# Two stacked LSTM layers: fourteen upper cells by seven block products with sums of weights, and the program written out

**Trace summary.** How to read it: one execution, slowest core, us unless ns; L and a number is a source line. 1 busy time by engine, 2 the same in 40 slices (tenths; PEclk the granted TensorE clock), 3 DMA queues, 4 the chain that set the end, 5 groups by cost and what they waited for, 6 DMA issues and landing times.

```text
span 1082.6 us, 14274 instructions
## 1 busy us (share of the span) xinstructions
PE 1062.0 (98%) x4905; PEld 509.7 (47%) x4905; DVE 724.6 (67%) x1155; ACT 517.2 (48%) x757; POOL 318.4 (29%) x353
## 2 busy tenths in 40 slices
PE   8699999999999999999999999999999999999998
PEld 6444444444445444444445444444444544444445
DVE  5489966666767866556867865567676775666554
ACT  3466444444555544434564544345554544444433
POOL 7650055524430055542440035552450000000000
PEclk9799999999999999999999999999999999999999
DMA  9310100000101100000010010000010110000001
GB/s 264 74 19 9 31 3 3 2 1 2 31 2 40 25 10 2 2 2 1 5 29 36 5 33 2 3 2 2 2 32 1 40 30 1 1 0 1 1 1 39
DMA packets 32082, 21.26 MB, mean 20 GB/s; under 512 B 19629, under 2 KB 25865, under 8 KB 32019
## 3 DMA queue, kind: packets, MB, share of 16 engines
q1 hardware_dynamic: 21223, 19.25, 6.2%
q0 software_dynamic: 9984, 1.12, 2.9%
q10 hardware_dynamic: 812, 0.07, 0.1%
HBM read 9.92 MB, written 4.19 MB: 13 GB/s over the span
## 4 chain that ended last, share of the span: by engine, by line
PE 96%; issue 1%; DVE 1%; ACT 1%; another core or an unknown queue 0%; DVEq 0%; ACTq 0%; POOL 0%; POOLq 0%
PE acc L1547 53%; PE acc L1538 29%; PE acc L1532 5%; PE aux L1774 2%; PE acc L1361 2%; PE aux L1449 1%; PE acc L1605 1%; PE acc L1614 1%; PE aux L1482 1%; PE aux L1374 0%; PE aux L1663 0%; PE aux L1488 0%; PE aux L1462 0%; ACT gates L849 0%; PE aux L1622 0%
## 5 line engine op out<-in xcount | busy, mean ns | idle before, releaser
L1547 PE MATMUL acc<-h_part,wh 128*128 128x512 f16 (+1 forms) x2640 | 644.2, 380 | 0.0
L1547 PEld LDWEIGHTS acc<-h_part,wh 128*128 128x128 f16 x2640 | 240.3, 98 | 314.6 <-issue 55.4
L1538 PE MATMUL acc<-h_part,wh 128*128 128x512 f16 (+1 forms) x1440 | 346.8, 379 | 0.5 <-DVE gates L1160 0.5
L849 ACT ACTIVATE gates<-acc,gate_bias,unscale 128x512 f32<-128x512 f32 x246 | 189.5, 777 | 305.1 <-PE acc L1547 261.8
L849 ACT ACTIVATE gates<-gates,gate_bias,unscale 128x512 f32<-128x512 f32 x242 | 190.1, 811 | 143.9 <-DVE gates L1160 129.2
L1538 PEld LDWEIGHTS acc<-h_part,wh 128*128 128x128 f16 x1440 | 139.9, 98 | 171.8 <-issue 6.8
L666 POOL DMA_INDIRECT feat<-in_L_rec_region_tbl,region_idx x160 | 158.8, 993 | 170.6 <-PE acc L1547 129.8
L1160 DVE TENSOR_TENSOR gates<-acc,emb_gates 128x512 f32<-128x512 f32 x239 | 160.3, 687 | 51.1 <-PE acc L1547 45.2
L666 POOL DMA_INDIRECT feat<-in_L_rec_poi_tbl,poi_idx x120 | 115.5, 963 | 109.1 <-PE acc L1547 89.6
L1532 PE MATMUL acc<-x_in,wx 96*128 96x512 f32 (+1 forms) x239 | 133.6, 565 | 0.3 <-issue 0.2
L1207 DVE TENSOR_TENSOR h_full<-gates,tanh_c 128x512 f32<-128x512 f32 x120 | 82.6, 688 | 73.6 <-ACT tanh_c L856 70.1
(11 more groups left out here) (185 smaller groups left out, 428.0 us busy)
## 6 DMA issues: line engine op xcount, KB each, us to landing
out<-y SPq DMA_DIRECT2D x16, 256.0 KB, 2.1
x_in<-conv_hi SPq DMA_DIRECT2D x56, 64.0 KB, 2.0
feat<-in_L_rec_region_tbl,region_idx POOLq DMA_INDIRECT x160
w<-in_L_rec_W SPq DMA_DIRECT2D x4, 512.0 KB, 5.2
w_nat<-in_L_rec_Whh SPq DMA_DIRECT2D x2, 1024.0 KB, 9.6
w<-in_L_rec_W SPq DMA_DIRECT2D x1, 2048.0 KB
feat<-in_L_rec_poi_tbl,poi_idx POOLq DMA_INDIRECT x120
x_in<-conv_lo SPq DMA_DIRECT2D x28, 64.0 KB, 2.0
```

What stands on the lines that cost most here:

```text
L849: nc.scalar.activation(gates[layer][:, j, g, :], source, ACT.Tanh if g == GATE_G else ACT.Sigmoid, bias=gate_bias[:, layer, m:m + 1], scal ...
L1538: mm = nc.tensor.matmul(bank, wh[:, 1, a, c, rows], h_part[0][:, s.write_slot, b, c, :], start=(c == 0 and a == b == HI), stop=(s.first an ...
L1547: mm = nc.tensor.matmul(bank, wh[:, own_w, a, c, rows], h_part[layer][:, s.read_slot, b, c, :], start=False, stop=(c == HK - 1 and a == LO))
```

**Starting point.**

| what | before |
|---|---|
| time, median of 3 runs (lowest to highest) | 1076.36 us (1075.54 to 1076.51) |
| the profiled execution: own time, span | 1084.42 us, 1082.6 us |
| mean granted TensorE clock | 0.992 of full speed |
| TensorE busy | 1062.0 us, 98% of the span, 4905 matmuls |
| VectorE busy | 724.6 us, 67%, 1155 instructions |
| ScalarE busy | 517.2 us, 48%, 757 instructions |
| GpSimd busy | 318.4 us, 29%, 353 instructions |
| chain of work that ended last | TensorE 96%, issue 1%, VectorE 1%, ScalarE 1% |
| TensorE's waits, all named ones together | 16 us; the longest 4.8 us, for ScalarE's `feat_t` in the opening |

**Computes.**

```python
def step(carry, xt):
    h, c = carry
    g = xt @ Wih.T + h @ Whh.T + bias          # 1024 gates: i, f, g, o of 256 each
    i, f, gg, o = jnp.split(g, 4, axis=-1)
    c = sigmoid(f) * c + sigmoid(i) * tanh(gg)
    h = sigmoid(o) * tanh(c)
    return (h, c), h
h = _lstm_layer(x, Wih0, Whh0, bih0, bhh0)     # lower layer
h = _lstm_layer(h, Wih1, Whh1, bih1, bhh1)     # upper layer
last = h[:, -1, :]
y = ((last @ W1 + b1) @ W2 + b2) @ W3 + b3
```

**Change tried.** Fourteen upper cells (steps 4 and 5 of the first batch, 2 to 5 of the others) are computed as two-by-two block products by Winograd's form of Strassen's method: the weights are split by output half `j` and input half `c`, the samples into two halves of 256 columns, and seven products of blocks stand for eight. Each product covers both sources (lower `h` and own `h`), three fp16 parts and two gates, 12 matmuls of 256 columns; there are two pairs of gates, so 14 products. The four sums of weight blocks (`w_form`) are made once by VectorE in two upper cells of the first batch; the four sums of blocks of `h` (`t_full`, then a high part by ScalarE and a low part by VectorE) are made in each cell that feeds a fast one. Products that several outputs share are added up in PSUM, copied by ScalarE and added by VectorE. In these cells and the lower cells between them, `c`, `h` and their parts are made for both halves at once (1024 columns), and the high part of `h` is cast by ScalarE, where VectorE did it before. `tanh(c)` goes into the place of gate i. Row scales are shared by the two output halves. All loops over batches and steps are written out.

```diff
@@ stages
-        with eng.Fori(0, steps - 6) as u:
-            ...
-            yield "cell", Cell(0, t, (tile + 8, half + 2, rec + 2, half + 2), bank, (1, tile), ...)
-            yield "cell", Cell(1, None, (tile, half, rec, rec + 2), bank, (0, tile + 16), slots=(even, odd))
+        first_fast = FIRST_OF_ALL if isinstance(n, int) and n == 0 else FIRST7
+        for t in range(FIRST7, first_fast):
+            ...
+            before.fill = t - FIRST7
+            ...
+        low = lower(first_fast + 1, None, before)
+        yield low
+        first = fast(first_fast)
+        yield "upper", first, low[1]
+        if first_fast == FIRST7:
+            for t in range(FIRST7 + 1, last_t - 2):
+                tail = fast(t - 1)
+                low = lower(t + 1, tail)
+                ...
+                yield low
+                yield "upper", fast(t), low[1]
+        low = lower(last_t - 1, fast(last_t - 3))
+        yield low
+        ...
+        end = fast(last_t - 2)
+        yield "upper", end, low[1]
+        low = lower(last_t, end)
+        yield low
+        yield "rest", low[1]
 ...
-    with eng.Fori(0, nbatch - 1) as n:
+    yield from body(0, True)
+    for n in range(1, nbatch - 1):
         yield from body(n, True)
     yield from body(nbatch - 1, False)
@@ ScalarE
+            def lower_acts(s, tail, plain_tail):
+                ...
+                if tail is not None:
+                    act.wait_ge(part_sum, sums + 4)
+                    quarter(tail, 0, GATE_F, RIGHT, gates[1][:, 0, GATE_F, RIGHT], count=True)
+                    act.wait_ge(part_acc, steps + 14)
+                    quarter(tail, 1, GATE_F, LEFT, half_bank(A2, 0), count=True)
+                    quarter(tail, 0, GATE_O, RIGHT, gates[1][:, 0, GATE_O, RIGHT], count=True)
+                    quarter(tail, 1, GATE_O, LEFT, half_bank(A2, 1), count=True)
+                gate_act0(s, 0, GATE_I)
+                if tail is not None:
+                    tanh_both(tail)
+                gate_act0(s, 0, GATE_G)
+                gate_act0(s, 0, GATE_F)
+                if tail is not None:
+                    put_h_hi(tail)
+                ...
+                    put_t_hi(forms)
+                gate_act0(s, 0, GATE_O)
+                for g in s.gates:
+                    gate_act0(s, 1, g)
+
+            def upper_acts(s, low):
+                steps, sums = s.fast * STEPS7, s.fast * ADDS7
+                act.wait_ge(h_done[1], ahead + s.half)
+                for bank, source, step in ((B1, A1, 1), (B2, A2, 2)):
+                    act.wait_ge(part_acc, steps + step)
+                    nc.scalar.copy(bank, source).then_inc(part_copy, 1)
+                for bank, pair, step in ((B1, (GATE_I, GATE_G), 3), (B2, (GATE_F, GATE_O), 4)):
+                    act.wait_ge(part_acc, steps + step)
+                    for a, g in enumerate(pair):
+                        quarter(s, 0, g, LEFT, half_bank(bank, a))
+                tanh_both(low)
+                act.wait_ge(part_acc, steps + 5)
+                nc.scalar.copy(gates[1][:, 1, PAIR_A, RIGHT], gate_pair(E1)).then_inc(part_copy, 1)
+                act.wait_ge(part_acc, steps + 6)
+                nc.scalar.copy(gates[1][:, 0, PAIR_A, RIGHT], gate_pair(A1)).then_inc(part_copy, 1)
+                put_h_hi(low)
+                act.wait_ge(part_acc, steps + 7)
+                nc.scalar.copy(gates[1][:, 1, PAIR_B, RIGHT], gate_pair(E2)).then_inc(part_copy, 1)
+                if low.forms is not None:
+                    put_t_hi(low)
+                act.wait_ge(part_acc, steps + 9)
+                nc.scalar.copy(gates[1][:, 0, PAIR_B, RIGHT], gate_pair(A2)).then_inc(part_copy, 1)
+                ...
@@ VectorE
+            def t_forms(s):
+                ...
+                nc.vector.tensor_tensor(t_full[:, 0:2, :], h4[:, 1:4:2, :], h4[:, 0:2, :], ALU.subtract)...
+                nc.vector.tensor_tensor(t_full[:, 2, :], h4[:, 3, :], t_full[:, 0, :], ALU.subtract)...
+                nc.vector.tensor_tensor(t_full[:, 3, :], h4[:, 2, :], t_full[:, 2, :], ALU.subtract)...
+            def lower(s, tail, plain_tail):
+                if tail is not None:
+                    both_fc(tail)
+                    add_embeddings(s, *places[0])
+                    both_c(tail)
+                    add_embeddings(s, *places[1])
+                    add_embeddings(s, *places[2])
+                    both_h(tail)
+                    if tail.forms is not None:
+                        t_forms(tail)
+                    both_lo(tail)
+                    add_embeddings(s, *places[3])
+                    add_embeddings(s, *places[4])
+                    if tail.forms is not None:
+                        t_low(tail)
+                    for place in places[5:]:
+                        add_embeddings(s, *place)
+                ...
+            def upper(s, low):
+                both_ig(low)
+                both_fc(low)
+                both_c(low)
+                both_h(low)
+                if low.forms is not None:
+                    t_forms(low)
+                both_lo(low)
+                part_sums(s, 0)
+                if low.forms is not None:
+                    t_low(low)
+                for k in range(1, ADDS7):
+                    part_sums(s, k)
+                both_ig(s)
@@ TensorE
+            def fast_cell(s, low):
+                ...
+                def product(bank, pair, left, right, opens, tiles=0):
+                    for a, g in enumerate(pair):
+                        cols = slice(a * HALF, (a + 1) * HALF)
+                        for layer in range(2):
+                            for w, x in ((HI, HI), (HI, LO), (LO, HI)):
+                                mm = nc.tensor.matmul(bank[:, cols], weights(left, layer, w, g),
+                                                      moving(right, layer, x), ...)
+                    ...
+                    mm.then_inc(part_acc, 1)
+                ...
+                pe.wait_ge(h_done[0], s.half + HK)
+                pe.wait_ge(h_done[1], s.half + ahead)
+                ...
+                product(A1, FIRST_PAIR, A11, B11, True, 1)
+                product(A2, SECOND_PAIR, A11, B11, True)
+                pe.wait_ge(part_copy, copies + 1)
+                product(B1, FIRST_PAIR, A12, B21, False, 1)
+                pe.wait_ge(part_copy, copies + 2)
+                product(B2, SECOND_PAIR, A12, B21, False)
+                pe.wait_ge(gate_sum, low.tile + 7)
+                pe.wait_ge(t_done[0], s.fast + 1)
+                pe.wait_ge(t_done[1], s.fast + 1)
+                pe.wait_ge(forms_ready, 2 * FORMS)
+                product(E1, FIRST_PAIR, S1, T1, True, 1)
+                product(A1, FIRST_PAIR, S2, T2, False)
+                pe.wait_ge(gate_sum, low.tile + 8)
+                product(E2, SECOND_PAIR, S1, T1, True, 1)
+                pe.wait_ge(part_copy, copies + 3)
+                product(E1, FIRST_PAIR, S4, B22, False)
+                product(A2, SECOND_PAIR, S2, T2, False, 1)
+                pe.wait_ge(part_copy, copies + 4)
+                product(A1, FIRST_PAIR, S3, T3, False)
+                pe.wait_ge(part_copy, copies + 6)
+                product(A2, SECOND_PAIR, S3, T3, False, 1)
+                pe.wait_ge(part_sum, sums + 2)
+                product(A1, FIRST_PAIR, A22, T4, False)
+                pe.wait_ge(part_copy, copies + 5)
+                product(E2, SECOND_PAIR, S4, B22, False, 2)
+                pe.wait_ge(part_sum, sums + 3)
+                product(A2, SECOND_PAIR, A22, T4, False)
```

More of the change, by code:

```diff
@@ L25 @@
 EXP_LEAST = 121 * EXP_ONE
-SCALE_FROM = (127 + 14 + 127) * EXP_ONE
-UNSCALE_BY = 14 * EXP_ONE
+SCALE_FROM = (127 + 12 + 127) * EXP_ONE
+UNSCALE_BY = 12 * EXP_ONE
 PAIR = 2
@@ L43 @@
 BIAS_AT = 64
+FORMS = 4
+STEPS7 = 14
+COPIES7 = 6
+ADDS7 = 4
+FIRST7, LAST7 = 2, 5
+UNITS7 = LAST7 - FIRST7 + 1
+FIRST_OF_ALL = 4
+PAIR_A = slice(0, 4, 2)
+PAIR_B = slice(1, 4, 2)
 SPREAD_ORDER = (1, 2, 3, 0, 0, 1)
@@ L60, in __init__ @@
         self.sums_head = False
+        self.fast = None
+        self.forms = None
+        self.forms_of = None
+        self.opens7 = False
+        self.fill = None
         self.spread = False
@@ L101, in counts, with fast @@
         return self.tile(t), self.halves + 2 * t, rec, (self.halves if layer == 0 else self.recs) + 2 * t
+    def fast(self, t):
+        return self.batch * UNITS7 + (t - FIRST_OF_ALL)
 def plain(v):
@@ L128, in early_cells @@
     bank = 14 % 4
-    return (make_cell(base, 1, 0, bank, (0, base.tile(2)), last_t),
-            make_cell(base, 0, 2, (bank + 6) % 4, (1, base.tile(1)), last_t),
-            make_cell(base, 1, 1, (bank + 6) % 4, (0, base.tile(3)), last_t))
+    upper, lower, upper_next = (make_cell(base, 1, 0, bank, (0, base.tile(2)), last_t),
+                                make_cell(base, 0, 2, (bank + 6) % 4, (1, base.tile(1)), last_t),
```

(192 more changed lines are left out.)

147 lines of the change are left out of this document (123 added, 24 removed).

**Forecast.** The prediction took TensorE, busy for 98% of the span, to set the time. From 1076 us it took 31 for fewer columns, added 10 for waits and 1 for weight sums: 1056 us, range 1047 to 1070.

**After the run.** Run time went down by 2.6%.

The changed kernel takes 1047.89 us (median of four runs, 1047.56 to 1048.03) against 1076.11 us before (four runs, 1075.54 to 1076.51): 28.2 us less, a ratio of 0.9738 with a 95% interval of 0.9721 to 0.9755.

A forecast was written before the change was run, and what follows sets the result against it.

The forecast's parts named there:

- A product of twelve matmuls of 256 columns takes 1.32 us and a fast cell 18.5 us: TensorE in the fourteen fast upper cells: 18.5 us each against 20.7 for a plain one, saving 31 us in all.
- TensorE waits 0.7 us a cell, 10 us in all: Fast cells: TensorE waits for the copy of A1 into B1, queued behind the last lower gates, and elsewhere; 10 us added.
- similar points: Other places, not named, where TensorE would wait as for the A1 copy; included in 0.7 us a cell, 10 us altogether.
- ScalarE and VectorE fit at some 85%, but barely: Pair of fast upper and lower cell, 30.7 us on TensorE: ScalarE about 25 us of work, VectorE about 26.
- `h` of a fast cell is split some 9 us into the next lower cell: Lower cell after a fast cell: h is split about 9 us into its 12.2 us, early enough for TensorE.
- The weight sums cost 1 to 2 us in the first batch: Sums of weight blocks in two cells of the first batch: another 1 to 2 us, entered in the sum as 1.
- Writing the loops out moves nothing: Loops over batches and steps: they cost TensorE nothing that its waits show, so writing them out changes no time.
- The way in which it could have ended slower: Longer ScalarE-VectorE hand-overs: each fast cell waits 3 us instead of 0.7, ending near 1087 us; chance of slower 0.10.

**Why the prediction was right in its direction, and too careful in its sum.**

The main cause of the measured 28.2 us is TensorE: it set the pace before and still does, and each of fourteen upper cells streams 43,008 columns where it streamed 49,152. With two of the fourteen products done twice, so that a cell streams 49,152 columns again and all the rest stays changed, the kernel took 1080.1 us against 1076.0 before; with only the loops of the kernel before written out it took 1075.2. So the columns carry the gain, and neither the written-out program nor the other engines' new division of work gives any that could be shown. With a plain cell's columns the new form costs 4 us, for its narrower matmuls and its weight sums.

Point by point:

- *A product of twelve matmuls of 256 columns takes 1.32 us and a fast cell 18.5 us, 2.2 us less than a plain one and 31 us over fourteen.* Held, a little better than that. A fast cell of 168 such matmuls shows 1.31 us a product. From the start of its first matmul to that of the next cell a cell without waits is 18.26 us, a plain one 20.53. The lower cell behind it is 12.41 us in place of 12.51, and that belongs to the same saving: its first matmul is recorded some 28 ns after the start of the upper cell's last one, which now has 256 columns in place of 512. A pair saves 2.37 us, 33.2 over fourteen. The Trainium skill ("TensorE: Matmul & The Clock Gate", section "Back-to-back issue gap") gives N/2.4 + 2.5 ns from one matmul to the next at the full clock, as the gap of an isolated one: 216 ns for 512 columns and 109 ns for 256. The trace agrees, with 1.295 us for six of 512 and 1.31 for twelve of 256, though here they stand in a stream. The same section of the Trainium skill has streams with weight loads at about 131 ns for 512 columns; the trace has 216 in such a stream, and the measurement decides.
- *TensorE waits 0.7 us a cell, 10 us in all, where the first product's copy from its bank A1 to bank B1 queues behind the last lower gates, and at similar points.* This is the term that was mis-sized. The place was right: this copy, on ScalarE behind the last lower gates, releases the third product. But the cells show 0.2 us of it in most fast cells and 0.8 at the end of the first three batches, where the next batch's features and embeddings are put through ScalarE ahead of it, and none in the first fast cell of the later batches: 4.3 us over fourteen cells. The "similar points" had no wait. With that copy alone put one gate earlier the kernel took 1043.5 us, 4.4 less, and of the waits 0.1 us was left in three cells.
- *ScalarE and VectorE fit at some 85%, but barely.* In a pair of 30.9 us they are busy for 23.6 and 24.5 us, 76% and 79%; the estimates were 25 and 26. Passes over 1,024 columns were priced without a row of that width, at 1.0 us on ScalarE and 1.2 on VectorE; they took some 1.05 and 1.22. What nearly ran out was not their time. With two products left out of each cell the kernel fell only to 1038.4 us in place of 1011, for the most part because ScalarE's copy of one product's bank (A2) stood behind two casts; with the same instructions in another order it took 1017.1.
- *`h` of a fast cell is split some 9 us into the next lower cell.* Held. In the last batch the low part is done at 897.15 us, 9.5 us after that lower cell began at 887.64, and TensorE needs it at about 12.4.
- *The weight sums cost 1 to 2 us in the first batch.* Held. One lower cell there is 13.59 us in place of 12.51, with a wait of 0.8 us for VectorE's embedding sum: 1.1 us.
- *Writing the loops out moves nothing.* Not shown to be otherwise: written out, the kernel before took 0.8 us less, with an interval that reaches no difference. Its trace lacks 1.2 us by which TensorE is late where the loop over batches turns, which the prediction put at nothing.

The sum as measured: 33.2 us less for the columns, 4.3 more for waits and 1.1 for the weight sums, 27.8, and about 1 us less for the loops, if that is real; the times differ by 28.2. The prediction, 1056 us, had 31 where 33.2 stood and 10 where 4.3 stood, and so came out 8 us high; the measured 1047.9 us lies just inside the lower end of its range, 1047 to 1070. The way in which it could have ended slower, 3 us of wait in every fast cell (1088 us by its own terms, where it says near 1087), didn't come near: the longest such wait in the trace is 0.8 us.

**What to carry to other kernels.**

Where TensorE sets the pace without gaps, price an algebraic saving of products by the columns at the width that they will really have, and then follow one period through the other engines' queues in order, since a full sum of busy times says little of where TensorE will wait. An engine that works in the order of its queue delays TensorE by what stands ahead of a small copy: put the pieces that release TensorE ahead of casts whose reader is far away (one copy moved by one gate was worth 4.4 us here). When a change brings less than its share, try another order of the same instructions before calling the engine full.

**What the runs showed of the hardware.**

A weight load of 128 columns shows 98 ns in the trace, beside 109 ns from one matmul of 256 columns to the next; a fast cell of 168 of them ran without a gap, so that the loads stayed hidden at this width, with their busy time at 71% of a pair of a lower and a fast cell (21.9 of 30.9 us) where it was 45% before.

VectorE's operations on two fp32 operands took about 425, 688 and 1,222 ns at 256, 512 and 1,024 columns: one pass over 1,024 is some 150 ns cheaper than two over 512. The Trainium skill ("VectorE: DVE Perf Modes", section "The TRN2 errata — SBUF-src ops pay a fixed extra latency per instruction") gives (N+151)/0.96 ns for a sum of two fp32 tensors, which is 424, 691 and 1,224 ns; the traces agree to within 1%.
